# Latent attention on eight cores: score products as 64x64 array tiles, grouped by four heads of both sequences

**Trace summary.** How to read it: one execution, slowest core, us unless ns; L and a number is a source line. 1 busy time by engine, 2 the same in 40 slices (tenths; PEclk the granted TensorE clock), 3 DMA queues, 4 the chain that set the end, 5 groups by cost and what they waited for, 6 DMA issues and landing times.

```text
span 402.6 us, 8362 instructions; the slowest of 8 cores (396.1 to 402.6 us)
## 1 busy us (share of the span) xinstructions
PE 319.9 (79%) x2735; PEld 223.0 (55%) x2735; DVE 275.4 (68%) x686; ACT 258.7 (64%) x676; POOL 208.4 (52%) x237
## 2 busy tenths in 40 slices
PE   0779988611999999157699999999999999988752
PEld 0447566401577777014466667676676767665621
DVE  2278576777497787235577867888878896856563
ACT  0578767315466665025989897979889797986232
POOL 4478766653533330268575756757576474511130
PEclk9999898555899999758999999999999999999875
DMA  4622313272222421000000000000000000000000
GB/s 120 207 71 82 97 50 105 92 210 89 43 50 54 52 51 30 27 13 15 0 15 1 15 0 15 2 2 15 0 15 8 1 9 2 7 2 2 7 7 22
DMA packets 12224, 16.16 MB, mean 40 GB/s; under 512 B 1955, under 2 KB 9254, under 8 KB 12182
## 3 DMA queue, kind: packets, MB, share of 16 engines
q1 hardware_dynamic: 9718, 12.53, 10.6%
q0 software_dynamic: 1248, 2.56, 3.7%
q10 hardware_dynamic: 1216, 0.53, 0.5%
HBM read 13.05 MB, written 2.56 MB: 39 GB/s over the span
## 4 chain that ended last, share of the span: by engine, by line
PE 50%; ACT 17%; issue 11%; DVE 10%; POOL 8%; DMA 4%; ACTq 0%; POOLq 0%; DVEq 0%
PE bank L1281 4%; PE bank L840 4%; PE bank L841 4%; POOL perceiver_rnorm L1059 4%; PE bank L842 4%; ACT probs L1097 4%; PE bank L1318 4%; ACT perceiver_q_diag L1082 3%; PE bank L868 2%; PE bank L1239 2%; PE bank L1219 2%; PE bank L1207 2%; PE bank L1209 2%; ACT perceiver_squares L1108 2%; DMA ctx_rows<-ctx 2%
## 5 line engine op out<-in xcount | busy, mean ns | idle before, releaser
L1059 POOL TENSOR_TENSOR perceiver_rnorm<-perceiver_square_sums,half_pow 128x8 f32<-128x8 f32 x48 | 82.9, 1736 | 42.9 <-DVE perceiver_square_sums L1202 42.6
L1202 DVE TENSOR_REDUCE perceiver_square_sums<-perceiver_squares 128x8 f32<-128x512 f32 x48 | 31.5, 681 | 32.0 <-ACT perceiver_squares L1108 28.1
L1097 ACT ACTIVATE probs<-bank,perceiver_neg_peak 128x128 f32<-128x128 f32 x128 | 45.5, 372 | 0.4
L820 POOL DMA_INDIRECT experts_rows_blk<-z_out,row_of x23 | 22.2, 964 | 36.9 <-PE bank L850 25.5
L1318 PE MATMUL bank<-perceiver_kT,perceiver_q_diag 128*128 128x128 f32 x256 | 35.4, 281 | 4.0 <-ACT probs L1097 3.3
L1181 DVE SCALAR_TENSOR_TENSOR perceiver_qk_n<-perceiver_rnorm,bank 128x512 f32<-128x512 f32 x48 | 31.8, 681 | 8.8 <-POOL perceiver_rnorm L1059 8.8
L1108 ACT ACTIVATE perceiver_squares<-bank 128x512 f32<-128x512 f32 x48 | 27.7, 618 | 14.3 <-PE bank L1209 14.2
L1318 PEld LDWEIGHTS bank<-perceiver_kT,perceiver_q_diag 128*128 128x128 f32 x256 | 31.1, 191 | 7.2 <-issue 6.3
L1207 PE MATMUL bank<-w_h,perceiver_z_h 128*128 128x512 bf16 x80 | 31.7, 396 | 2.2 <-POOL perceiver_z_l L1053 2.2
L1208 PE MATMUL bank<-w_l,perceiver_z_h 128*128 128x512 bf16 x80 | 31.6, 395 | 0.0
L1209 PE MATMUL bank<-w_h,perceiver_z_l 128*128 128x512 bf16 x80 | 31.6, 395 | 0.0
(11 more groups left out here) (250 smaller groups left out, 884.2 us busy)
## 6 DMA issues: line engine op xcount, KB each, us to landing
attention_raw<-split_w SPq DMA_DIRECT2D x16, 480.0 KB, 3.5
sorted_y<-experts_rows_blk SPq DMA_DIRECT2D x23, 64.0 KB
ternary_raw<-tern_w SPq DMA_DIRECT2D x1, 768.0 KB, 6.2
z_out<-z_rows SPq DMA_DIRECT2D x8, 64.0 KB, 2.8
perceiver_w_out<-perc_out SPq DMA_DIRECT2D x1, 512.0 KB
out<-xres SPq DMA_DIRECT2D x8, 64.0 KB, 1.6
experts_rows_blk<-z_out,row_of POOLq DMA_INDIRECT x23
ctx_rows<-ctx ACTq DMA_DIRECT2D x1, 320.0 KB, 9.1
```

The costliest lines, as they stand in the source:

```text
L1059: pool.tensor_tensor(rnorm[:, b], square_sums[:, b], c.half_pow[:, 0:8], ALU.pow).then_inc(rnorm_done, 1)
L1097: act.activation(probs[:, b, u], ps_s[:, u * P:(u + 1) * P], ACT.Exp, bias=neg_peak[:, b, u:u + 1], accum_out=sums[:, b, u:u + 1]).then_in ...
L1202: dve.reduce_sum(square_sums[:, b], squares[:, b].rearrange("p (h d) -> p h d", d=D1), AX.X).then_inc(reduced, 1)
```

**Old kernel.**

- time, three runs: 418.21 (median), 404.92, 418.50 us
- profiled execution, its own time: 404.35 us
- its span, slowest core: 402.6 us
- spans of the eight cores: 396.1 to 402.6 us
- mean granted TensorE clock: 0.896 to 0.912 of full speed

**Task.**

```python
q = (ln @ Wq).reshape(b, m, h, d).transpose(0, 2, 1, 3)      # latents: 64 a sequence, 16 heads of 64
kv = jnp.concatenate([xn @ Wkv, ln @ Wkv], axis=1)           # 64 context rows + 64 latents = 128 keys
kv = kv.reshape(b, n + m, 2, h, d)
k = kv[:, :, 0].transpose(0, 2, 1, 3)
v = kv[:, :, 1].transpose(0, 2, 1, 3)
qn = rmsnorm(q, qn_g) * scale
kn = rmsnorm(k, kn_g)
sim = jnp.einsum('bhid,bhjd->bhij', qn, kn)
sim = jnp.where(padded_mask[:, None, None, :], sim, max_neg)
attn = jax.nn.softmax(sim.astype(jnp.float32), axis=-1)
out = jnp.einsum('bhij,bhjd->bhid', attn, v)
return out.transpose(0, 2, 1, 3).reshape(b, m, h * d) @ Wout + bout
```

**Patch.** A group becomes four heads (a quarter) of both sequences of a tile instead of eight heads of one. The scores become 64x64 stationary blocks, one for each head and sequence, on the four tiles of the array: the head's parity picks the rows and a PSUM bank of its own, the sequence picks the columns. Queries are copied once, without the block diagonal. The second score bank is taken from the query and key projections, which rotate over two banks instead of three. Key and value projections run for each sequence at half width. The diff, cut to its core:

```diff
-    kT = m.sb("kT", [P, 2, 4, P])
-    q_diag = m.sb("q_diag", [P, 2, 4, 2, P])
-    v = m.sb("v", [P, 4, HALF])
+    kT = m.sb("kT", [P, 2, 2, 2, P])
+    qT = m.sb("qT", [P, 2, 4, P])
+    v = m.sb("v", [P, 4, 2, QUARTER])
-    ps_kq, ps_s = banks[0:3], banks[3]
-    ps_vp, ps_o, ps_t = banks[5:8]
+    ps_kq, ps_o = banks[0:2], banks[2]
+    ps_vp, ps_t = banks[5], banks[7]
+    scores = ps_s[:].rearrange("p (r x) -> p r x", r=2)[:, :, 0:2 * P].rearrange("p r (u n) -> p r u n", u=2)
...
-                for h in range(2):
-                    r = slice(h * S, (h + 1) * S)
-                    act.activation(q_diag[r, hb, :, :, h * S:(h + 1) * S],
-                                   ps_t[r, :].rearrange("p (u q n) -> p u q n", u=4, q=2),
-                                   ACT.Identity, scale=qk_gain[r, :]).then_inc(q_copied, 1)
+                act.activation(qT[:, hb].rearrange("p u n -> p (u n)"), ps_t[:], ACT.Identity,
+                               scale=qk_gain[:]).then_inc(q_copied, 1)
...
-                act.activation(probs[:, b, u], ps_s[:, u * P:(u + 1) * P], ACT.Exp,
+                act.activation(probs[:, b, u], scores[:, u // 2, u % 2, :], ACT.Exp,
...
-            three(pe, ps_vp[:], keys_of(z_h, t, q), keys_of(z_l, t, q), slice(first, first + HALF)).then_inc(v_made, 1)
+            for q in range(2):
+                mm = three(pe, ps_vp[:, q * QUARTER:(q + 1) * QUARTER], keys_of(z_h, t, q), keys_of(z_l, t, q),
+                           slice(first, first + QUARTER))
+            mm.then_inc(v_made, 1)
...
-            for u in range(4):
-                for h in range(2):
-                    mm = pe.matmul(ps_o[h * D1:(h + 1) * D1, u * S:(u + 1) * S],
-                                   v[:, g % 4, u * P + h * D1:u * P + (h + 1) * D1],
-                                   probsT[:, b, u, h * S:(h + 1) * S], start=True, stop=True)
+            for u in range(2):
+                for q in range(2):
+                    for r in range(2):
+                        mm = pe.matmul(ps_o[r * D1:(r + 1) * D1, (2 * u + q) * S:(2 * u + q + 1) * S],
+                                       v[:, g % 4, q, u * P + r * D1:u * P + (r + 1) * D1],
+                                       probsT[:, b, 2 * r + u, q * S:(q + 1) * S], start=True, stop=True)
...
-                b = n % 3
-                if n >= 3:
-                    pe.wait_ge(kq_normed, n - 2)
-                first = (W_KV if keys else W_Q) + half * HALF
-                x_h, x_l = (keys_of(v, t, q) if keys else latents_of(v, t) for v in (z_h, z_l))
-                three(pe, ps_kq[b][:], x_h, x_l, slice(first, first + HALF)).then_inc(kq_made, 1)
+                out = ps_kq[n % 2]
+                if n >= 2:
+                    pe.wait_ge(kq_normed, n - 1)
+                if keys:
+                    first = W_KV + quarter * QUARTER
+                    for q in range(2):
+                        mm = three(pe, out[:, q * QUARTER:(q + 1) * QUARTER], keys_of(z_h, t, q), keys_of(z_l, t, q),
+                                   slice(first, first + QUARTER))
+                else:
+                    first = W_Q + half * HALF
+                    mm = three(pe, out[:], latents_of(z_h, t), latents_of(z_l, t), slice(first, first + HALF))
+                mm.then_inc(kq_made, 1)
...
-            for u in range(4):
-                pe.matmul(ps_s[:, u * P:(u + 1) * P], q_diag[:, hb, u, q], kT[:, b, u],
-                          start=u == 0, stop=False, skip_group_check=True)
-            pe.matmul(ps_s[:].rearrange("p (u n) -> p u n", u=4)[:, :, context_of(q)], c.ones_b[0:1, :],
-                      mask_row[:, 2 * t + q:2 * t + q + 1, :].broadcast_to([1, 4, S]),
-                      start=False, stop=True, skip_group_check=True).then_inc(scores_done, 1)
+            for q in range(2):
+                rows = slice(q * S, (q + 1) * S)
+                for r in range(2):
+                    pe.matmul(scores[rows, r, :, context_of(q)], c.ones_b[0:1, 0:S],
+                              mask_row[:, 2 * t + q:2 * t + q + 1, :].broadcast_to([1, 2, S]),
+                              start=True, stop=False, skip_group_check=True)
+            for u in range(2):
+                for q in range(2):
+                    for r in range(2):
+                        dims = slice(r * D1, (r + 1) * D1)
+                        mm = pe.matmul(scores[q * S:(q + 1) * S, r, u, :],
+                                       qT[dims, hb, 2 * (g % 2) + u, q * S:(q + 1) * S],
+                                       kT[dims, b, q, u, :], start=False, stop=True, skip_group_check=True)
+            mm.then_inc(scores_done, 1)
```

More of the change, by code:

```diff
@@ L928, in experts, with perceiver @@
     return stage
-def perceiver(m, banks, late, c, a, xres, ctx_rows, context_mv, context_rstd, context_rstd_done, w_h, w_l,
+def perceiver(m, banks, ps_s, late, c, a, xres, ctx_rows, context_mv, context_rstd, context_rstd_done, w_h, w_l,
               share, slot, slots_done, sorted_y, experts_out):
-    G, HALF = 4 * NT, INNER // 2
+    G, HALF, QUARTER = 4 * NT, INNER // 2, INNER // 4
     OUT_LAG = 13
@@ L983, in perceiver @@
         "probs_normed", "probs_turned", "probsT_copied", "o_made", "o_copied", "y_made", "x_done"))
-    LOADED, READY = 16 * 4, 3
+    LOADED, READY = 16 * 4, 2
     def context_of(q):
@@ L1030, in gpsimd_start @@
     def gpsimd_start(pool):
-        pool.memset(q_diag[:], 0.0).then_inc(ready, 1)
         pool.wait_ge(slots_done, 1)
@@ L1066, in copy_keys @@
             act.wait_ge(scores_done, g - 1)
-        act.copy(kT[:, g % 2].rearrange("p u n -> p (u n)"), ps_t[:]).then_inc(kT_copied, 1)
+        act.copy(kT[:, g % 2].rearrange("p b u n -> p (b u n)"), ps_t[:]).then_inc(kT_copied, 1)
     def scalar(act, s):
@@ L1091, in scalar @@
                 act.wait_ge(o_made, g - 3)
-            act.copy(v[:, g % 4], ps_vp[:]).then_inc(v_copied, 1)
+            act.copy(v[:, g % 4].rearrange("p b n -> p (b n)"), ps_vp[:]).then_inc(v_copied, 1)
             act.wait_ge(peaks_done, g + 1)
@@ L1107, in scalar @@
                     act.wait_ge(reduced, n - 2)
-                act.square(squares[:, b], ps_kq[b][:]).then_inc(squared, 1)
+                act.square(squares[:, b], ps_kq[n % 2][:]).then_inc(squared, 1)
         if live(s, 8, G):
@@ L1132, in softmax @@
             dve.wait_ge(scores_done, g + 1)
-            dve.tensor_reduce(neg_peak[:, b], ps_s[:].rearrange("p (u n) -> p u n", u=4), AX.X,
+            dve.tensor_reduce(neg_peak[:, b].rearrange("p (r u) -> p r u", r=2), scores, AX.X,
                               ALU.max, negate=True).then_inc(peaks_done, 1)
@@ L1164, in vector @@
             g = s - 9
-            t, half, q = g // 4, (g // 2) % 2, g % 2
+            t, quarter = g // 4, g % 4
             dve.wait_ge(o_made, g + 1)
@@ L1168, in vector @@
                 dve.wait_ge(y_made, t - 1)
-            dve.tensor_copy(oT[:, t % 2, 4 * half:4 * half + 4, q, :],
-                            ps_o[:, 0:4 * S].rearrange("p (u n) -> p u n", u=4)).then_inc(o_copied, 1)
+            dve.tensor_copy(oT[:, t % 2, 2 * quarter:2 * quarter + 2].rearrange("p u b n -> p (u b n)"),
+                            ps_o[:, 0:4 * S]).then_inc(o_copied, 1)
         if live(s, 4, G):
@@ L1182, in vector @@
                                          rnorm[:, b].rearrange("p (h o) -> p h o", o=1).broadcast_to([P, 8, D1]),
-                                         1e8 / 8, ps_kq[b][:].rearrange("p (h d) -> p h d", d=D1),
+                                         1e8 / 8, ps_kq[n % 2][:].rearrange("p (h d) -> p h d", d=D1),
                                          ALU.min, ALU.mult).then_inc(kq_normed, 1)
@@ L1213, in turn_keys @@
         if g % 2 == 0:
-            pe.wait_ge(q_copied, 2 * (g // 2 + 1))
+            pe.wait_ge(q_copied, g // 2 + 1)
         else:
@@ L1244, in tensor @@
             g = s - 7
-            t, half, q = g // 4, (g // 2) % 2, g % 2
-            first = W_KV + INNER + half * HALF
+            t, quarter = g // 4, g % 4
+            first = W_KV + INNER + quarter * QUARTER
             if g >= 2:
@@ L1289, in tensor_rest @@
             g = s - 3
-            t, half, q = g // 4, (g // 2) % 2, g % 2
+            t, half, quarter = g // 4, (g // 2) % 2, g % 4
             if g % 4 == 0:
@@ L1310, in tensor_rest @@
             g, b = s - 6, s % 2
-            t, q, hb = g // 4, g % 2, (g // 2) % 2
+            t, hb = g // 4, (g // 2) % 2
             if g % 2 == 0:
-                pe.wait_ge(q_copied, 2 * (g // 2 + 1))
+                pe.wait_ge(q_copied, g // 2 + 1)
             pe.wait_ge(kT_copied, g + 1)
@@ L1624, in build @@
         m = Mem(nc, ctx)
-        banks = [m.ps(f"bank{i}") for i in range(8)]
+        two_banks = ctx.enter_context(nc.psum_tensor("bank", [P, 1024], F32))
+        banks = [m.ps(f"bank{i}") for i in range(6)]
+        banks[3:3] = [two_banks[:, i * 512:(i + 1) * 512] for i in range(2)]
```

(4 more changed lines are left out.)

**Forecast.** TensorE was taken as the nearest bound of the latent attention stage, ScalarE next. Scores -5, masks and array shapes +3, half-width projections +1.5, query copy -6, two banks +3 gave -3.5 us from 404.9: 401 us, range 390 to 415.

**Effect.** Run time went up by 2.9%.

| | before | after |
|---|---|---|
| time, four runs each | 418.21, 418.50, 404.92, 403.92 us | 415.91, 417.78, 432.07, 416.49 us |
| ratio after to before | | 1.0294, 95% interval 1.0246 to 1.0342 |
| profiled execution, its own time | 404.35 us | 415.91 us |
| its span, slowest core | 402.6 us | 414.2 us |

Executions in which the cores of a die ran at a lower clock throughout are left out of the ratio; the others stand at about 404 us before and 416.5 us after. The change made the kernel slower by 2.9%.

A forecast was written before the change was run, and what follows sets the result against it.

The forecast's parts named there:

- The bank wait: Latent attention, even steps: the second product waits for the same step's normalization, up to 0.4 us in crowded steps, about 3 us lost.
- The scores' own time: Score passes on TensorE in latent attention: two tiles overlap, 0.8 us a step for 0.97, 5 us saved in all.
- the rival account: Sixteen score passes don't overlap: 1.94 us a step, time near 435 us; slower by over 2% was given 0.24.
- What that bought: TensorE in latent attention: scores save 5 us; masks and array shape changes cost 3, half-width projections about 1.5.
- The query copy: One full-height copy for two, about 0.7 us for 1.39; the key turn's 16 waits of 0.36 us go, 6 us saved.
- The half-width projections: Twelve half-width projection products for six on TensorE in latent attention, costing about 1.5 us.
- The sum: Whole kernel: -5 + 3 + 1.5 - 6 + 3 = -3.5 us from 404.9 us, giving 401 us.

**Why the prediction was wrong.**

The forecast was 401 us, a gain of 3.5; measured were 416.5 us, a loss of about 12. It is outside the range of 390 to 415 and on the other side. **The main cause is the rotation of the query and key projections over two PSUM banks instead of three.** Put alone into the kernel before, it made it slower by 22.7 us (403.9 to 426.5). In a variant with the ternary part moved behind the latent attention, where a bank is free, giving the changed kernel its third bank back took 17.1 us off (453.6 to 436.5).

- **The bank wait, the step that failed.** The forecast named the right wait but priced it at 3 us: 0.4 us, in the crowded even steps only, read by laying the new wait over the trace of the kernel before. It looked at one of the two products that newly depend on a normalization of their own step, the second product of an even step. The other, the key product of an odd step, was left out, and the old trace already shows it: in one odd step the product begins at 301.85 us and the normalization ends at 303.84. Laid over that whole trace, the rule gives 5.7 us in even steps and 21.9 us in odd ones; two banks alone cost 22.7 us. In the trace after, TensorE stands 24.5 us for the normalization, 22 times, 1.1 us each: 7.1 us in even steps and 17.4 in odd ones. Part of it is VectorE's fixed order. In one odd step the awaited normalization's input was ready at 309.67 us and VectorE started it at 312.34, never idle, since its order puts the softmax, ternary work and the output copy first. In the variant without ternary work in these steps, the changed kernel came within 2.3 us of its base instead of 12.
- **The scores' own time** was forecast at 0.8 us a step for 0.97; it fell to 0.43 us for sixteen 64x64 passes, 27 ns each against 121 ns of a full pass. So all four tiles overlap; the rival account, that they wouldn't and the time would be 435 us, fell. The Trainium skill, "TensorEngine Tiling (Array Packing)", section "Tiling Modes", has 64x64 as four independent tiles that load and multiply in parallel; the trace agrees. From the start of the score block's loads to the next instruction's it is 1.30 us before (298.10 to 299.40) and 0.83 us after with the four mask products (295.06 to 295.89), 1.00 us with the 0.17 us of idle time ahead of them.
- **What that bought** was forecast at 5 us, less 4.5 for masks and half-width products, so 0.5 in all. In the variant with the ternary part behind, the kernel before took 451.2 us, and the changed one with three banks and the old two query copies 449.1: 2.1 us, less than the intervals resolve. The small total fits, but not for the forecast's reasons, which is luck: the score block with its masks became 0.30 us a step shorter on TensorE, an estimated 10 us in 32 steps, and the half-width products cost nothing. It was the premise that failed there, that time freed on TensorE comes off the whole. From 240 to 280 us TensorE was busy 38.8 of 40 us in that variant of the kernel before, and 36.6 in the changed one with two copies: the time freed on it alone turned into waiting. The busy share had misled: in the same 40 us of the former, TensorE's weight loads filled only 27.6 us, and ScalarE was busy for 32.4.
- **The query copy** was forecast at 6 us, from TensorE's 16 waits of 0.36 us. The wait did go: on TensorE's matmuls it summed to 5.4 us before and to 0.8 after. But the copy was worth 12.7 us: that is what the changed kernel with three banks, ternary part behind, lost when the copy was cut in two again (436.5 to 449.1). Sixteen saved copies of 0.69 us make 11 us, so about the whole of ScalarE's time counted, and not the visible wait alone. In that run ScalarE has 25% of the chain that ended last, and 12% with one copy. The Trainium skill, "TensorEngine Tiling (Array Packing)", section "Performance Considerations", says under "PSUM Bottleneck" that tiling speeds up TensorE but not the reading of PSUM. The runs agree: of 14.8 us gained with three banks, 12.7 came with the shorter copy out of PSUM.
- **The half-width projections** cost nothing that a row shows: matmuls of 256 columns start every 0.11 us, six in about the time of three of 512 columns at 0.21 us.
- **The sum.** Between the kernel before with two banks (426.5 us) and the changed kernel (416.5 us), which differ in everything but the banks, lie 10 us of gain; 22.7 of loss and 10 of gain make the measured 12 or so. The forecast had 3 of loss and 6.5 of gain.

What stays open: how the wait would behave if only VectorE's order were changed. Moving the projections behind the scores was tried in its place: TensorE's wait for the normalization fell from 24.5 to 4.9 us, but with the squares and their sums later the kernel took 432.7 us. The price of the second query copy was measured only in the variant with the ternary part behind.

**What to carry to other kernels.**

When a buffer is taken out of a rotation, list every product that uses it, in every kind of step, with the release that it now depends on, and set each of them against the old trace. Here the product that was looked at had 5.7 us of new wait in the old trace, and the one that wasn't had 21.9. Then look up where the release stands in the other engine's fixed order and what that engine does first. Where two engines are both busy over 80% of a stretch, price a saving by experiment: here 11 us off the less busy engine gave 12.7, and about 10 us off the busier one (32 x 0.30) by itself almost nothing. A good change can be hidden by its price: here, in the variant with the ternary part behind, a bank cost 17 us and hid a gain of 15.

**What the runs showed of the hardware.**

- A ScalarE copy of 64 partitions by 512 float32 took 683 ns and one of 128 partitions 687 ns: two half-height copies cost twice one of full height.
- Sixteen 64x64 float32 passes of 128 columns were loaded in 0.43 us, sixteen 128x64 passes of 64 columns in 0.55 us: twice the columns, in less time. I had expected the first to take longer. Each float32 product is two passes on the same tile, and that didn't keep the four tiles from overlapping.
